# Projections of a transformer layer chunk by chunk, beside the preparation of the next 512 tokens

## The diff under test

The projections of a chunk start once that chunk alone and the first weight blocks are ready; the other eight weight blocks are turned between the first four outputs. The preparation of the next chunk (moments, normalising, clipping, split, transposes) is put between the twelve outputs of a chunk, on every engine. A tile of x is kept as four strips of 256 words in the place where the queries of the same chunk are written, so that a chunk's queries overwrite only its own x. All clipping goes to GpSimd, copying the turned weights and values goes from VectorE to ScalarE, and the weights have eight load buffers, of which the memory is that of the later chunks of x. Values are turned after output 3 instead of 5. The preparation of queries and keys for attention starts after chunk 1, and the scores and maxima of the first 14 blocks of queries are taken between the outputs of chunks 2 and 3; the outputs of chunk 3 then use three PSUM banks instead of six.

```diff
+EARLY = 14
...
+def early_rows(c, p):
+
+    n = 12 * c + p - 34
+    return range(n, n + 1) if 0 <= n < EARLY else range(0)
...
+        x_all = view(zone_a, 0, 16384).rearrange("p (b n c) -> p b n c", b=2, n=16)
+
+        def x_tile(i):
+            c, j = i // 4, i % 4
+            return x_all[:, c // 2, 4 * j:4 * j + 4, 256 * (c % 2):256 * (c % 2) + 256]
+
+        def quarters(v):
+            return v.rearrange("p (n c) -> p n c", n=4)
+
+        wraw = view(zone_a, 32, 8192).rearrange("p (n c) -> p n c", n=8)
...
+        def output_bank(n):
+
+            return n % 6 if n < 36 else 3 + n % 3
...
-                sp.dma_start(wraw[:, k % 2, :], src[w0:w0 + P, :]).then_inc(w_sem[k % 2], 16)
-
-            load_x(0)
+                if k >= 8:
+                    sp.wait_ge(s["sgn_done"], k - 7)
+                    sp.wait_ge(s["abs_done"], k - 7)
+                src, w0 = WSRC[QKV[k]]
+                sp.dma_start(wraw[:, k % 8, :], src[w0:w0 + P, :]).then_inc(s[f"w_in{k % 8}"], 16)
+
             load_w(0)
             load_w(1)
-            load_x(1)
+            load_x(0)
+            load_w(2)
+            load_w(3)
             for k, (v, n, c0) in enumerate(((sq, FQ, 0), (sk, FK, 8), (sv, FK, 10), (so, FQ, 12))):
                 sp.dma_start(spar[:, c0:c0 + n], v.rearrange("(t p) -> p t", p=P),
                              allow_slow_non_contiguous=True).then_inc(s["par_in"], 16)
-            for k in range(2, 6):
+            for k in range(4, 8):
                 load_w(k)
-            load_x(2)
+            load_x(1)
             for m, zsrc in enumerate((gz, uz)):
                 sp.dma_start(znat[:, m * 1024:(m + 1) * 1024].rearrange("t (g c) -> t g c", g=KT),
                              zsrc.rearrange("g (t c) -> t g c", c=P)).then_inc(s["znat_in"], 16)
             sp.dma_start(znat[:, 2048:3072], dz).then_inc(s["znat_in"], 16)
-            for k in range(6, 9):
+            for k in range(8, NW):
                 load_w(k)
+            sp.wait_ge(s["sgn_done"], NW)
+            sp.wait_ge(s["abs_done"], NW)
+            load_x(2)
             load_x(3)
-            for k in range(9, NW):
-                load_w(k)
-
             sp.wait_ge(s["z_ok"], 1)
...
+            def clip(c):
+                for i in range(4 * c, 4 * c + 4):
+                    pool.wait_ge(s["norm_ok"], i + 1)
+                    nc.gpsimd.tensor_scalar(x_tile(i), x_tile(i), 64.0, -64.0, amin, amax).then_inc(s["xp_ok"], 1)
+
+            clip(0)
             pool.wait_ge(s["cm_ok"], 1)
             nc.gpsimd.partition_all_reduce(cmr, cm, P, RMAX).then_inc(s["cmr_ok"], 1)
-
-            pool.wait_ge(s["qkv_pe"], 12 * NC)
-            pool.wait_ge(s["lq_ok"], 10 * NC + 1)
+            for c in range(1, NC):
+                clip(c)
+
+            pool.wait_ge(s["kv_out"], 32)
+            pool.wait_ge(s["xp_ok"], NX)
             nc.gpsimd.memset(kst[96:98, :, :], MU).then_inc(s["const_ok"], 1)
...
+            def high(i):
+                act.wait_ge(s["xp_ok"], i + 1)
+                if i >= 2:
+                    act.wait_ge(s["xh_pe"], i - 1)
+                    act.wait_ge(s["l_ok"], i - 1)
+                A(quarters(hst[:, i % 2, :]), x_tile(i), ACT.Copy, scale=fl[:, i:i + 1]).then_inc(s["h_ok"], 1)
...
             signs(0)
+            signs(1)
+            evac_weights(0)
+            signs(2)
+            evac_weights(1)
+            evac_weights(2)
             deviation(0)
-            for bt in range(4):
-                if bt + 1 < 4:
-                    signs(bt + 1)
-                for i in range(4 * bt, 4 * bt + 4):
...
+            def evac_output(c, p):
+                n = 12 * c + p
+                act.wait_ge(s["qkv_pe"], n + 1)
+                if n >= 2:
+                    act.wait_ge(s["r_ok"], n - 1)
+                A(y2[:, p % 2, :], ps[:, output_bank(n), :], ACT.Copy, scale=cc[:, QKV[p]:QKV[p] + 1]).then_inc(s["y_ok"], 1)
+
+            def head(c, p):
+                f, b, s2 = QKV[p], c // 2, c % 2
+                act.wait_ge(s["r_ok"], 12 * c + p + 1)
+                z, f0, k = (qz, b * 8 + f, 0) if f < 8 else (kz, b * 2 + (f - 8), 1)
+                A(z[:, f0, 0, s2 * 512:(s2 + 1) * 512], r2[:, p % 2, :], ACT.Copy, scale=fac[:, k:k + 1]).then_inc(s["h2_ok"], 1)
+
+            def evac_turned_values(c):
+                b, s2 = c // 2, c % 2
+                for fv in range(2):
+                    act.wait_ge(s["v_pe"], 2 * c + fv + 1)
+                    src = ps[:, 6 + fv, :].rearrange("p (t g d) -> p g t d", t=4, g=4)
+                    A(vz[:, b * 8 + fv * 4:b * 8 + fv * 4 + 4, 4 * s2:4 * s2 + 4, :], src, ACT.Copy,
+                      scale=fac[:, 2:3]).then_inc(s["v_out"], 1)
+
+            for c in range(NC):
+                i = 4 * (c + 1)
                 for p in range(12):
-                    f = QKV[p]
-                    act.wait_ge(s["qkv_pe"], 12 * c + p + 1)
-                    act.wait_ge(s["r_ok"], 12 * c + p + 1)
-                    A(y2[:, p % 2, :], ps[:, p % 6, :], ACT.Copy, scale=cc[:, f:f + 1]).then_inc(s["y_ok"], 1)
+                    evac_output(c, p)
                     if p >= 3:
...
+                        head(c, p - 1)
+                    if p == 4:
+                        evac_turned_values(c)
+                    if c + 1 < NC:
+                        if p == 1:
+                            deviation(c + 1)
+                        elif p == 5:
+                            high(i)
+                            high(i + 1)
+                            evac_high(i)
+                        elif p == 6:
+                            evac_low(i)
+                            high(i + 2)
+                            evac_high(i + 1)
+                        elif p == 7:
+                            evac_low(i + 1)
+                            high(i + 3)
+                            evac_high(i + 2)
+                        elif p == 8:
+                            evac_low(i + 2)
+                            evac_high(i + 3)
+                        elif p == 9:
+                            evac_low(i + 3)
+                head(c, 11)
...
+            magnitude(0)
+            magnitude(1)
+            dve.wait_ge(s["x_in0"], 64)
+            moments(range(4))
             statistics(0)
...
+            magnitude(2)
+            inverse_deviation(0)
+            normalise(range(4))
+            magnitude(3)
+            low(0)
+            low(1)
+            magnitude(4)
+            low(2)
+            magnitude(5)
+            low(3)
+            for k in range(6, NW):
+                magnitude(k)
...
+            def guard_output(c, p):
+                dve.wait_ge(s["y_ok"], 12 * c + p + 1)
+                if c or p:
+                    dve.wait_ge(s["r_ok"], 12 * c + p)
+                if c and p < 2:
+                    dve.wait_ge(s["v_pe"], 2 * (c - 1) + p + 1)
+                guard(y2[:, p % 2, :], rv2[:, p, :] if p < 2 else r2[:, p % 2, :], fin).then_inc(s["r_ok"], 1)
...
-            for i in range(LEAD):
+            for c in range(NC):
+                i = 4 * (c + 1)
+                for p in range(12):
+                    if c + 1 < NC:
+                        if p == 0:
+                            dve.wait_ge(s[f"x_in{c + 1}"], 64)
+                            moments((i, i + 1))
+                        elif p == 1:
+                            moments((i + 2, i + 3))
+                            statistics(c + 1)
+                        elif p == 2:
+                            inverse_deviation(c + 1)
+                            normalise((i, i + 1))
+                        elif p == 3:
+                            normalise((i + 2, i + 3))
+                        elif 6 <= p < 10:
+                            low(i + p - 6)
+                    for r in early_rows(c, p - 1) if p else ():
+                        row_max(r)
+                    if p >= 4:
+                        dve.wait_ge(s["lq_ok"], 10 * c + p - 3)
+                    guard_output(c, p)
+                    if p >= 3:
+                        tail(c, p - 1)
+                tail(c, 11)
+                for r in early_rows(c, 11):
+                    row_max(r)
+
+            for i in range(EARLY, LEAD):
                 row_max(i)
...
+            def turn_weights(k):
+                pe.wait_ge(s["sgn_done"], k + 1)
+                if k >= 2:
+                    pe.wait_ge(s["wT_out"], k - 1)
+                for t in range(KT):
+                    last = TR(bank16(4 + k % 2)[:, t * P:(t + 1) * P], wsg[:, k % 2, t * P:(t + 1) * P], id16[:])
...
+            def turn_high(i):
+                pe.wait_ge(s["h_ok"], i + 1)
+                if i >= 1:
+                    pe.wait_ge(s["xh_out"], i)
+                for t in range(KT):
+                    last = TR(bank16(6)[:, t * P:(t + 1) * P], hst[:, i % 2, t * P:(t + 1) * P], id16[:])
+                last.then_inc(s["xh_pe"], 1)
...
+            def project(c, p):
```

(209 more changed lines are left out.)

155 lines of the change are left out of this document (25 added, 130 removed).

## What the kernel has to compute

```python
xn = layernorm(x)                       # x: 2 x 1024 x 1024 f32, no learned scale
def bitnet_linear(x, w, scale):         # signs of w, one scale per output channel
    s = max(mean(abs(w), axis=1), 1e-8)
    return nan_to_num(einsum(x, sign(w / s)) * s * scale)
q = bitnet_linear(xn, q_weight, q_scale)     # 1024 channels, 32 heads of 32
k, v = ...                                   # 256 channels each, 8 key and value heads
a = softmax(q k^T / sqrt(32)) v              # per head, 1024 x 1024 scores, no mask
attn = bitnet_linear(a, o_weight, o_scale)
ffn = (silu(xn @ gate) * (xn @ up)) @ down   # gate, up, down dequantised from 4-bit integers, 3584 wide
out = x + attn + ffn
```

## Where the time went without the edit

| | |
|---|---|
| time, median of 3 runs | 2541.43 us (2540.97 to 2541.54) |
| the profiled execution | 2542.98 us, its span 2541.0 us |
| TensorE busy | 2384.1 us (94%) |
| VectorE busy | 1826.3 us (72%) |
| ScalarE busy | 1549.7 us (61%) |
| GpSimd busy | 983.7 us (39%) |
| stretch of the projections, 134.27 to 305.90 us | TensorE busy 171.56 us, VectorE 103.97, ScalarE 56.06, granted clock 0.99 |
| stretch 306.00 to 345.00 us | TensorE busy 27.93 us, VectorE 30.28, granted clock 0.54 |
| stretch 50.00 to 100.00 us | TensorE busy 19.66 us, VectorE 36.82, ScalarE 27.88, granted clock 0.57 |

### One profiled run, no edit

The page is one execution under the profiler, slowest core; times in us unless marked ns, Lnnn a source line. Parts: engine busy times, 40 slices in busy tenths (PEclk is TensorE's granted clock), DMA queues, the critical chain, the costliest instruction groups (busy, mean ns, idle before and its releaser), DMA issues.

```text
span 2541.0 us, 33630 instructions
## 1 busy us (share of the span) xinstructions
PE 2384.1 (94%) x12408; PEld 969.4 (38%) x12408; DVE 1826.3 (72%) x2362; ACT 1549.7 (61%) x1988; POOL 983.7 (39%) x545
## 2 busy tenths in 40 slices
PE   2399899999999999997699999999999999999998
PEld 1344323333333333332344444444444444444444
DVE  6756587777777777771646777777777777777777
ACT  3533347777777777776225666666665566666664
POOL 1000038989999999998000121121001111221000
PEclk9599979999999999998799999999999999999999
DMA  4100035555555555564221111112112311113111
GB/s 171 66 4 34 11 79 82 87 90 81 91 79 88 90 82 91 79 93 60 100 95 42 34 50 34 34 50 100 42 37 98 106 34 34 50 34 145 64 41 67
DMA packets 173710, 174.65 MB, mean 69 GB/s; under 512 B 87586, under 2 KB 119202, under 8 KB 173558
## 3 DMA queue, kind: packets, MB, share of 16 engines
q1 hardware_dynamic: 111286, 150.62, 18.9%
q0 software_dynamic: 62272, 22.03, 11.3%
HBM read 160.08 MB, written 65.45 MB: 89 GB/s over the span
## 4 chain that ended last, share of the span: by engine, by line
PE 90%; DVE 4%; DMA 1%; ACT 1%; issue 1%; SPq 1%; POOL 1%; DVEq 0%; ACTq 0%; POOLq 0%
PE ps L1309 30%; PE ps L1325 15%; PE ps L1212 10%; PE ps L1185 10%; PE ps L1201 8%; PE ps L1160 7%; PE ps L1224 4%; PE ps L1289 4%; DVE zone L934 1%; DVE zone L812 1%; POOL zone L504 1%; PE ps L1341 0%; DMA zone<-in_L_attn_o_weight_dram 0%; DVE zone L781 0%; DVE zone L782 0%
## 5 line engine op out<-in xcount | busy, mean ns | idle before, releaser
L1309 PE MATMUL ps<-xT,zone 128*128 128x512 f16 x3584 | 774.6, 379 | 3.6 <-DVE zone L1098 2.8
L934 DVE TENSOR_REDUCE zone<-ps 128x1 f32<-128x512 f32 x1024 | 637.5, 682 | 180.2 <-PE ps L1185 180.2
L657 ACT ACTIVATE zone<-ps,sm 128x512 f32<-128x512 f32 x1024 | 626.1, 690 | 183.1 <-PE ps L1201 181.3
L504 POOL TENSOR_TENSOR zone<-zone 128x1024 f32<-128x1024 f32 x256 | 633.4, 2582 | 114.4 <-PE ps L1224 73.3
L1075 DVE TENSOR_SCALAR ps<-ps,zone_c 128x1024 f32<-128x1024 f32 x392 | 506.8, 1293 | 161.2 <-PE ps L1309 159.2
L725 ACT ACTIVATE ps<-ps,zone_c 128x1024 f32<-128x1024 f32 x392 | 426.6, 1088 | 261.4 <-PE ps L1309 259.6
L1309 PEld LDWEIGHTS ps<-xT,zone 128*128 128x128 f16 x3584 | 350.2, 98 | 427.3 <-DVE zone L1098 4.2
L1185 PE MATMUL ps<-zone 96*128 96x512 f16 x1024 | 402.5, 395 | 11.2 <-DMA zone<-zone 10.5
L1201 PE MATMUL ps<-zone 98*128 98x512 f16 x1024 | 388.2, 382 | 4.0 <-ACT zone L657 4.0
L1325 PE MATMUL ps<-zone 128*128 128x512 f16 x1792 | 387.1, 379 | 0.0
L1086 DVE TENSOR_SCALAR ps<-ps,zone_c 128x1024 f32<-128x1024 f32 x216 | 279.2, 1293 | 93.1 <-PE ps L1325 92.9
(11 more groups left out here) (127 smaller groups left out, 1281.8 us busy)
## 6 DMA issues: line engine op xcount, KB each, us to landing
zone<-dequantised SPq DMA_DIRECT2D x84, 512.0 KB, 3.6
dequantised<-zero_points SPq DMA_DIRECT2D x84, 256.0 KB, 4.0
zone<-zone SPq DMA_DIRECT2D x384, 32.0 KB, 2.3
zone<-_attn_hidden_states_dram SPq DMA_DIRECT2D x16, 512.0 KB, 6.5
zone<-inverse_sums SPq DMA_DIRECT2D x128, 64.0 KB, 2.1
attention<-zone SPq DMA_DIRECT2D x32, 256.0 KB, 2.0
xT<-attention SPq DMA_DIRECT2D x4, 2048.0 KB, 13.2
dequantised<-in_L_ffn_gate_w_dram POOLq DMA_DIRECT2D x28, 256.0 KB, 6.2
```

Of the source, the lines that this page charges most:

```text
L504: nc.gpsimd.tensor_tensor(duo[n % 3], prob[:, e % 8, :], prob[:, (e + 2) % 8, :], add).then_inc(s["sum_ok"], 1)
L657: A(prob[:, e % 8, m % 2 * 512:(m % 2 + 1) * 512], ps[:, 3 + m % 3, :], ACT.Exp, scale=gam[:, 0:1]).then_inc(s["exp_ok"], 1)
L934: V.tensor_reduce(mxs[:, u % 2, half, i % 16:i % 16 + 1], ps[:, (2 * i + half) % 3, :], AX, amax).then_inc(s["max_ok"], 1)
L1309: last = MM(ps[:, 4 * s2 + 2 * m + c, :], ring[:, buf, m * H + g * P:m * H + (g + 1) * P], xT[:, hf, part, g, c * 512:(c + 1) * 512], star ...
```

## Timing with the edit

Faster: a run takes 1.7% less time than it did.

The changed kernel takes 2497.61 us (median of 4 runs, 2495.33 to 2499.38), the kernel before beside it 2541.48 us: 43.9 us less, a ratio of 0.9827 with an interval of 0.981 to 0.9844. Its profiled execution has a span of 2496.4 us, where that of before had 2541.0 us.

A forecast was written before the change was run, and what follows sets the result against it. Three serial stages were assumed: preparation, TensorE-bound projections, and an attention start waiting for loads and row maxima. Projections ending near 52+166+25+8+25+6 = 282 us gain 24, the handover 21, 45 in sum: 2496 us, 2478 to 2518 in 8 of 10 cases.

The forecast's parts named there:

- Both halves of the sum: Up to the attention loop: projections ending at 282 us instead of 306, 24 us, plus some 21 us gained in the handover.
- The step that failed: Preparation and projections: no large work is removed; projections beginning after one chunk end near 282 us instead of 306.
- the first output at 52 us: Start of projections: data in by about 20 us, 30 to 35 us more of preparation, first output 82 us earlier.
- 33 us to transposes between the outputs: TensorE's path in projections: 24 groups of eight transposes cost 25 us, eight weight groups between outputs another 8.
- 39 us for what stands between projection matmuls: TensorE between outputs: 25 us for tile transposes, 8 for weight groups, 6 for 14 early blocks of scores.
- 20 us to waits: TensorE in projections: waits for guarded values and split in chunk 0, shortly in chunks 1 and 2, charged 20 us.
- 5 to a low clock: TensorE in projections: a lower clock behind the waits, charged 5 us.
- 166 forecast: Projection matmuls: unchanged at 41.44 us for twelve outputs, 166 us in all.
- VectorE's guarded values: Chunk 0: TensorE waits after output 3 for these values, part of the 20 us charged for all waits.
- the first split tile of the next chunk: Projections: TensorE waits for the split before the next transposes, shortly in chunks 1 and 2; within 20 us for waits.
- The handover: From projections to steady attention loop: 14 score blocks done and loads made, 11 blocks left, about 15 us; some 21 gained.
- The way to slower: Projections: in-order queues chain the engines, low clock holds, over 80 us added, ending near 2580 us; chance of slower 0.04.

## Afterwards

### Why the predicted time was right, and where its steps were not

The changed kernel took 2497.6 us against 2541.5 us, 43.9 us less; 2496 us had been forecast, from projections that start after one chunk and overlap the preparation of the next, and from a shorter handover to attention. Both halves of the sum came out (24 us forecast and 21.4 measured at the end of the projections, 21 and 22 in the handover). The first did so by luck: three of its terms were off by 10 to 18 us, and not all the same way.

**The main cause of the gain.** It is no single one: four parts add up, and the overlap of preparation and projections is, as built, not the largest. With all chunks prepared before the first projection and the old handover to attention, but with the change's buffers and its division of the work among the engines, the kernel already was 20.1 us faster than before. With the overlap it was 30.6 us faster, with queries and keys loaded early 36.9 us, and with the first 14 blocks of scores taken between outputs 43.9 us. So quicker preparation brought 20 us, the overlap 10, early loads 6 and early scores 7. With early loads and early scores in both kernels the overlap again brought 10 us. It brought so little because the change also put a small store behind large loads, which held the overlapped stage for 15 us (below). With that store issued first the kernel took 2483.0 us, and the overlap is then worth 25 us, more than the quicker preparation: the kernel with all chunks prepared first, and with the early loads and early scores, took 2507.7 us, and nobody waits for the store in it. The whole gain is there at the first key scores (342.89 us before, 299.18 after), and nothing after them changed.

**The step that failed: what the earlier end of the projections is due to.** The forecast said that the change removes no large work and let the earlier start alone carry the 24 us by which it had the projections end sooner. The preparation itself got quicker. Done as a block it ended at 115.7 us instead of 134.3 us. Of the 21.4 us by which the projections end sooner, the quicker preparation gives 19.5 and the overlap 11.1; the early loads take 1.3 back and the early scores 7.8. In the kernel before, weight blocks had two load buffers and were taken three by three between the chunks, and its chain of work goes through weight loads four times (5.90 us at 13.81 us, and these):

```profile
36.13 3.57 DMA zone<-in_L_attn_q_weight_dram
...
64.60 3.95 DMA zone<-in_L_attn_k_weight_dram
...
93.46 4.35 DMA zone<-in_L_attn_v_weight_dram
```

In SyncE's rows of after, the last two loads of any weight are issued far sooner:

```profile
25.95 0.85 SPq L273 DMA_DIRECT2D zone<-in_L_attn_k_weight_dram  x2
```

The chain of the quicker preparation alone goes through no weight load, but at 57.66 us through 7.9 us of loads of x, which now wait until the weights have been used. This points at the eight buffers, but does not show it: how much of the 18.6 us is due to them, how much to copies that left VectorE, to clipping that went to GpSimd and to the loops that were unrolled, was not separated.

**The overlap: the start too late, the losses too small.** The forecast put the first output at 52 us; it came at 42.4. In the changed kernel the data of the first chunk were there at 12.6 us; the 20 us that the forecast had for them are the end of a load of query weights. The work on them took 29.9 us, for a forecast of 30 to 35. It gave 33 us to transposes between the outputs, at 1 us for eight; on a TensorE that has the full clock eight take 0.6 us, and all 32 groups were busy for 20.1 us. With the scores it had 39 us for what stands between projection matmuls, and this came to 26.5 us, turned values and all. Against that it gave 20 us to waits and 5 to a low clock, which cost 37.5 and about 9.4 us. With 168.7 us for the projections (166 forecast) the sum is 42.4+168.7+26.5+37.5+9.4 = 284.5 us for a forecast 282: a start and transposes that were put too dear made up for waits that were put too cheap. That is luck.

**The largest wait had another cause.** The forecast had TensorE wait in chunk 0 for VectorE's guarded values. It did, for 18.0 us, but VectorE was idle too: ScalarE stood for 14.1 us on the store of the zero points, which the change had put behind 4 MB of loads in SyncE's queue. With that store alone moved ahead of the loads the kernel took 2483.0 us, about 15 us less; TensorE's idle time in the projections fell from 37.5 to 24.3 us, nearer to the 20 forecast. In the kernel before this store stood behind the loads as well, but the last of them had been issued at 93.46 us, 40 us earlier:

```profile
133.15 0.34 SPq L277 DMA_DIRECT2D zero_points<-zone  x1
```

The new order of SyncE's queue stood in the diff, and the forecast had not followed who waits for the store.

**Waits in each chunk.** That TensorE would wait shortly for the first split tile of the next chunk was right: 3.5, 5.3 and 6.5 us. Behind each of them TensorE was slow for a while (the granted clock was 0.53 from 98.9 to 105.0 us): one output of sixteen matmuls took 5.8, 5.9 and 5.4 us, and 3.45 us at the full clock. With the split moved one output later on all engines the kernel took 2492.1 us, 5.5 us less, although 13.0 of the 15.3 us of waiting stayed; about half of the gain came from projection matmuls that were less slow behind the waits.

**The handover.** Some 21 us were forecast and 22 measured (37.0 us before, 14.7 after). The early scores give 15 of them and the early loads 7. Nearly eight had been paid for in the chunks, where the forecast had 6: without the early scores the projections end 7.8 us sooner, so that the early scores are worth 7 us net and not 15.

**The way to slower** was a low clock through all projections. It did not come: chunks 1 and 2 had a granted clock of 0.94, and a slow TensorE cost about 9.4 us. The price put on it, over 80 us, does not follow from the forecast's own figures: twelve outputs take 41.44 us, so that half speed in all four chunks adds 166 us.

### What to carry to other kernels

When a stage is cut up to overlap with the next, ask first what it would take if it were only quicker: here that gave 20 us. The overlap on top of it gave 10 us as built, and 25 us with one small store issued sooner, so that its worth is not known before its waits have been looked at. After moving loads, look at every small transfer that now stands behind them in the same queue, and at who waits for it. A wait that the profile puts down to an engine which was idle itself belongs to whatever that engine waited for.

### What the runs showed of the hardware

VectorE's float32 instructions were up to three times as long while GpSimd was clipping. The time line of the kernel after, in chunk 1:

```profile
137.59 0.43 DVE L937 TENSOR_SCALAR zone<-zone 128x512 f32<-128x512 f32 x1
...
141.01 2.71 POOL L506 TENSOR_SCALAR zone<-zone 128x1024 f32<-128x1024 f32 x2 [46.16 <-DVE zone L873]
141.56 1.26 DVE L937 TENSOR_SCALAR zone<-zone 128x512 f32<-128x512 f32 x1
142.75 1.25 DVE L938 TENSOR_SCALAR zone<-zone 128x512 int32<-128x512 f32 x1
```

The same instruction took 0.43 us alone and 1.26 us beside GpSimd. The Trainium skill, SBUF — State Buffer, section "Who interferes with whom", says that GpSimd and VectorE in its two-port modes contend for one pair of ports, and that the one that starts first keeps it for the whole instruction. The trace agrees: if each of VectorE's two instructions waits for one of GpSimd's (1.35 us each, ending at about 142.4 and 143.7 us) and then takes its own 0.4 us, they end at 142.8 and 144.1 us, and the rows have 142.8 and 144.0. That lies ahead of the split on which TensorE waits, but no run took the clipping away, so its price is open.

A pause of TensorE cost twice: once by its length, and once more by the matmuls behind it. After 3.5 to 6.5 us of idling the first output of sixteen took 2.0 to 2.5 us longer than 3.45, and not longer after the pause of 6.5 us than after the one of 3.5. Its first matmuls came 0.43 us apart, at the lower of the two levels (1.2 GHz), the later ones 0.22 us (2.4 GHz).
